# Two transformer blocks on one core: four buffers for x and for the routed weights, first loads on two queues, other cyclic orders

**Profiler page.** One profiled execution on the slowest core, in us unless ns is written; L12 is line 12 of the kernel. 1 busy time (PEld: TensorE's weight loads), 2 busy tenths in 40 slices (PEclk: granted clock), 3 DMA queues, 4 the chain that ended last, 5 costly groups with the idle time before them and its releaser, 6 DMA issues. The chain is left out here.

```text
span 605.3 us, 8369 instructions
## 1 busy us (share of the span) xinstructions
PE 474.4 (78%) x2051; PEld 291.2 (48%) x2051; DVE 387.6 (64%) x1299; ACT 287.4 (47%) x581; POOL 302.2 (50%) x357
## 2 busy tenths in 40 slices
PE   1549999964999998755988898888088779998683
PEld 0214444423767666542555555555053336666442
DVE  3059999965699856641444444444267989998862
ACT  2346777624577554311333333333125368876450
POOL 4203555562358887770354445545304675666620
PEclk9859999985799999975999999999668779999898
DMA  3999750000111111112222222211312110000011
GB/s 80 327 422 364 309 189 1 1 0 17 36 49 59 46 46 42 49 53 52 69 69 65 64 70 70 66 54 35 97 42 69 36 35 1 18 19 18 18 35 35
DMA packets 47573, 47.33 MB, mean 78 GB/s; under 512 B 6659, under 2 KB 43153, under 8 KB 45480
## 3 DMA queue, kind: packets, MB, share of 16 engines
q1 hardware_dynamic: 43176, 38.28, 19.2%
q0 software_dynamic: 4352, 8.53, 4.2%
HBM read 18.33 MB, written 28.98 MB: 78 GB/s over the span
## 5 line engine op out<-in xcount | busy, mean ns | idle before, releaser
L965 POOL DMA_INDIRECT y_rows<-work,t_to x72 | 69.9, 971 | 88.0 <-ACT work L1046 75.9
L227 PE MATMUL psum<-work,w 128*128 128x512 f32 x176 | 87.3, 623 | 12.6 <-ACT work L458 12.6
L856 POOL DMA_INDIRECT x_rows<-R,r_slot x64 | 64.4, 1007 | 19.4 <-issue 18.6
L995 PE MATMUL psum<-experts,work 128*128 x144 | 70.2, 611 | 0.0
L227 PE MATMUL psum<-mid_work,up 128*128 128x512 f32 x96 | 53.1, 685 | 7.3 <-ACT mid_work L1228 6.2
L227 PEld LDWEIGHTS psum<-work,w 128*128 128x128 f32 x176 | 34.3, 200 | 46.0 <-issue 26.2
L1007 PEld LDWEIGHTS psum<-experts,work 128*128 128x128 f32 x288 | 34.8, 191 | 44.7 <-issue 44.7
L1007 PE MATMUL psum<-experts,work 128*128 x288 | 41.4, 287 | 16.5 <-DVE work L1079 16.5
L1070 DVE TENSOR_SCALAR t_weight<-t_side 128x2 f32<-128x2 f32 x36 | 6.1, 169 | 73.2 <-ACT work L1046 73.2
L1037 ACT ACTIVATE work<-psum 128x512 f32<-128x512 f32 x36 | 21.5, 597 | 48.2 <-PE psum L995 48.2
L223 PE MATMUL psum<-ident,R 128*128 128x128 f32 x96 | 15.9, 291 | 32.3 <-DVE R L288 26.7
(11 more groups left out here) (245 smaller groups left out, 1125.2 us busy)
## 6 DMA issues: line engine op xcount, KB each, us to landing
x_rows<-fill_row SPq DMA_DIRECT2D x16, 1056.0 KB, 8.8
t_in<-x_rows SPq DMA_DIRECT2D x72, 66.0 KB, 1.8
work<-y_rows SPq DMA_DIRECT2D x16, 256.0 KB, 3.3
work<-in_L_attn_x_dram SPq DMA_DIRECT2D x8, 256.0 KB, 3.5
experts<-in_L_ffn_w_dram SPq DMA_DIRECT2D x2, 1024.0 KB, 7.6
mid_work<-in_L_attn_x_dram SPq DMA_DIRECT2D x8, 256.0 KB, 3.0
out_dram<-mid_work SPq DMA_DIRECT2D x8, 256.0 KB, 2.3
y_rows<-work,t_to POOLq DMA_INDIRECT x72, 2.3
```

Of the source, the lines that this page charges most:

```text
L227: return pe.matmul(o, weight, x, start=start, stop=stop)
L856: pool.indirect_dma_start(x_rows, bass.IndirectOffsetOnAxis(r_slot[:, b, j, n:n + 1], 0), R[:, b, j, :], None, bounds_check=EMPTY + E * P ...
L965: pool.indirect_dma_start(y_rows, bass.IndirectOffsetOnAxis(t_to[k % OUT_RING][:, i:i + 1], 0), t_out[k % OUT_RING][:, i, :], None, bounds ...
L995: m = pe.matmul(t_gu(k)[:, i, :], t_x[k % X_RING][:, i, :], expert_cols[:, bass.ds(first_col[2 * k + i], 2 * HID)], start=True, stop=True)
```

**Starting point.**

| | before |
|---|---|
| median of 3 runs | 607.45 us (607.06 to 607.54) |
| the profiled execution | 607.01 us |
| its span in the profile | 605.3 us |
| TensorE busy | 474.4 us (78%) |
| VectorE busy | 387.6 us (64%) |
| ScalarE busy | 287.4 us (47%) |
| GpSimd busy | 302.2 us (50%) |
| mean granted TensorE clock | 0.899 |

**Reference program.**

```python
def _L0_attn_ref(x, ...):              # 16 heads, DK = 4, DV = 8
    h = _ln(x, ln_w, ln_b)
    q, k, v = h @ Wq, h @ Wk, h @ Wv   # each split into heads
    gk = log_sigmoid(h @ gk_w1 @ gk_w2 + gk_b2) / 16
    # per token: S = exp(gk) * S + k (outer) v;  o = q . S
    o = _gla(q * DK ** -0.5, k, v, gk)
    g = h @ Wg
    o = _rms(o, rms_w) * (g * sigmoid(g))
    x = x + o @ Wo
    h2 = _ln(x, ln_w, ln_b)
    return x + gelu(h2 @ W1 + b1) @ W2 + b2

def _L0_ffn_ref(x, ...):               # 8 experts, top 2, one shared expert
    shared_out = (silu(xf @ sw1) * (xf @ sw3)) @ sw2
    rw, sel = top_k(xf @ router_w.T + experts_bias, 2)
    # each token: softmax(rw) weighted sum of its two experts,
    # silu(xf @ w1[e]) * (xf @ w3[e]) @ w2[e]
    return moe_out + shared_out
```

**Patch.** x of the gated attention has four buffers in place of two; the first four batches' x are asked for before the later weights. The ten first loads have four semaphores in place of one; six of them are issued by ScalarE, the rest by SyncE. The identity matrix is made first on GpSimd, which also makes `spread_k` now. A fill block is issued in twos behind an x load, after three ahead of all. In the gated attention and the middle stage the pieces of a step stand in other orders on all engines, with the batch offsets that go with them (one step more in each stage), and some semaphores are merged. In the routed stage the weights have four buffers, and VectorE's loop takes the product and the copy ahead of the small operations on the indices.

```diff
-        g_x = [tok(0), tok(1)]
+        g_x = [tok(0), tok(1), tok(23), mtok(20)]
...
-        GLA_STEPS = range(B + 4)
+        GLA_STEPS = range(B + 5)
...
         def gla_sync(sp):
-            for b in range(2, B):
-                sp.wait_ge(g_xhat_ready, at(b - 1))
-                gla_load(sp, b)
-                for n in range(3):
-                    fill_rows(sp, 3 * (b - 2) + n)
+            for n in range(3):
+                fill_rows(sp, n)
+            for b in range(B):
+                sp.wait_ge(g_xhat_ready, b + 1)
+                if b + 4 < B:
+                    gla_load(sp, b + 4)
+                for n in range(2):
+                    fill_rows(sp, 3 + 2 * b + n)
...
-        MID_STEPS = range(B + 7)
+        MID_STEPS = range(B + 8)
...
-        t_weight = [sb(f"t_weight{q}", [P, 2]) for q in range(2)]
+        t_weight = [sb(f"t_weight{q}", [P, 2]) for q in range(OUT_RING)]
...
         def routed_dve(dve):
             dve.wait_ge(tile_expert_ready, 1)
             for s in range(PAIRS + 1):
+                k = s
+                if k < PAIRS:
+                    dve.wait_ge(t_silu_ready, k + 1)
+                    dve.wait_ge(t_prod_turned, at(k - 1))
+                    dve.tensor_tensor(t_prod[k % 2][:, :, :], t_gu(k)[:, :, HID:2 * HID], t_silu[k % 2][:, :, :], ALU.mult)\
+                       .then_inc(t_prod_ready, 1)
+                k = s - 1
+                if k >= 0:
+                    dve.wait_ge(t_prod_turned, k + 1)
+                    dve.wait_ge(t_down_done, at(k - 1))
+                    dve.tensor_copy(t_turn[k % 2][:, :, :, :].rearrange("p i c t -> p (i c t)"), bank[5 + k % 2][:, :])\
+                       .then_inc(t_turn_ready, 1)
                 k = s
                 if k < PAIRS:
...
                     dve.wait_ge(t_side_ready, k + 1)
-                    dve.wait_ge(t_out_ready, at(k - 1))
-                    dve.tensor_scalar(t_weight[k % 2][:, :], t_side[k % 2][:, :], -1.0, 0.5, ALU.mult, ALU.add).then_inc(t_weight_ready, 1)
-                    dve.wait_ge(t_silu_ready, k + 1)
-                    dve.wait_ge(t_prod_turned, at(k - 1))
-                    dve.tensor_tensor(t_prod[k % 2][:, :, :], t_gu(k)[:, :, HID:2 * HID], t_silu[k % 2][:, :, :], ALU.mult)\
-                       .then_inc(t_prod_ready, 1)
-                k = s - 1
-                if k >= 0:
-                    dve.wait_ge(t_prod_turned, k + 1)
-                    dve.wait_ge(t_down_done, at(k - 1))
-                    dve.tensor_copy(t_turn[k % 2][:, :, :, :].rearrange("p i c t -> p (i c t)"), bank[5 + k % 2][:, :])\
-                       .then_inc(t_turn_ready, 1)
+                    dve.wait_ge(t_out_ready, at(k - OUT_RING + 1))
+                    dve.tensor_scalar(t_weight[k % OUT_RING][:, :], t_side[k % 2][:, :], -1.0, 0.5, ALU.mult, ALU.add)\
+                       .then_inc(t_weight_ready, 1)
...
             gla_load(sp, 0)
-            with nc.allow_non_contiguous_dma(reason="a few hundred bias values, one to a partition"):
-                for dst, src in EARLY:
-                    sp.dma_start(dst, src).then_inc(early, 16)
-            gla_load(sp, 1)
-            sp.wait_ge(const_made, 2)
+            for dst, src in GATE_W:
+                sp.dma_start(dst, src).then_inc(gate_w_in, 16)
+            for dst, src in VALUES:
+                sp.dma_start(dst, src).then_inc(values_in, 16)
+            for b in range(1, 4):
+                gla_load(sp, b)
+            sp.wait_ge(pool_chain, 9)
...
         @block.scalar
         def _(act):
+            with nc.allow_non_contiguous_dma(reason="a few hundred bias values, one to a partition"):
+                for dst, src in KEYS:
+                    act.dma_start(dst, src).then_inc(keys_in, 16)
+                for dst, src in COLUMNS:
+                    act.dma_start(dst, src).then_inc(columns_in, 16)
             act.preload_act_table_set("natural_log_exp_and_others")
-            act.wait_ge(early, 16 * len(EARLY))
-            act.wait_ge(pool_chain, 14)
+            act.wait_ge(pool_chain, 13)
...
         @block.tensor
         def _(pe):
-            pe.wait_ge(const_made, 3)
-            pe.wait_ge(early, 16 * len(EARLY))
+            pe.wait_ge(const_made, 2)
+            pe.wait_ge(gate_w_in, 16 * len(GATE_W))
             pe.transpose(bank[0][0:LOWR, 0:P], gkw1[:, :], ident[:, :]).then_inc(prep_pe, 1)
             pe.wait_ge(prep_dve, 1)
             pe.matmul(bank[1][:, 0:HK], gkw1_t[:, :], gkw2[:, :], start=True, stop=True).then_inc(prep_pe, 1)
-            pe.wait_ge(prep_dve, 3)
```

More of the change, by code:

```diff
@@ L164, in build @@
         fill_made = sem("fill_made")
-        early = sem("early_weights")
+        gate_w_in = sem("gate_w_in")
+        columns_in = sem("columns_in")
+        keys_in = sem("keys_in")
+        values_in = sem("values_in")
+        spread_made = sem("spread_made")
         late_in = sem("late_weights")
@@ L433, in gla_act @@
+            if there(b):
+                dve.wait_ge(g_k_done, 4 * b + 2)
+                dve.wait_ge(g_v_ready, b + 1)
+                dve.tensor_tensor(g_kv[3][:, :], bank[7][:, :], g_v[:, :], ALU.mult).then_inc(g_kv_ready, 1)
             b = s
             if there(b):
-                act.wait_ge(g_moments_ready, b + 1)
-                act.activation(g_lnvar[:, :], g_moments[:, :, 1], ACT.Ln, bias=eps_row[:, 0:1]).then_inc(g_lnvar_ready, 1)
-                act.wait_ge(g_lnvar_ready, b + 1)
@@ L444, in gla_act @@
+            b = s - 2
+            if there(b):
+                dve.wait_ge(g_k_done, 4 * b + 3)
+                dve.tensor_tensor(g_kv[2][:, :], bank[6][:, :], g_v[:, :], ALU.mult).then_inc(g_kv_ready, 1)
+                dve.wait_ge(g_k_done, 4 * b + 4)
+                dve.tensor_tensor(g_kv[1][:, :], bank[5][:, :], g_v[:, :], ALU.mult).then_inc(g_kv_ready, 1)
+        def gla_act(act, s):
+            b = s - 3
             if there(b):
@@ L446, in gla_act @@
                 act.activation(g_v[:, :], bank[1][:, :], ACT.Copy).then_inc(g_v_ready, 1)
+            b = s - 1
+            if there(b):
+                act.wait_ge(g_rstd_ready, 2 * b + 1)
+                act.activation(g_rstd[:, :], g_lnvar[:, :], ACT.Exp, scale=-0.5).then_inc(g_rstd_ready, 1)
+            b = s - 3
+            if there(b):
                 act.wait_ge(g_ls_ready, b + 1)
-                act.activation(g_dec[:, :], g_ls[:, :], ACT.Exp, scale=1.0 / GATE_NORM).then_inc(g_dec_ready, 1)
-                act.wait_ge(g_dec_ready, b + 1)
+                act.activation(g_dec[:, :], g_ls[:, :], ACT.Exp, scale=1.0 / GATE_NORM).then_inc(g_hi_ready, 1)
+                act.wait_ge(g_hi_ready, 2 * b + 1)
+                act.wait_ge(g_spread_done, 4 * b)
                 act.activation(g_parts[:, :], g_dec[:, :], ACT.Copy).then_inc(g_hi_ready, 1)
+            b = s - 5
+            if there(b):
+                act.wait_ge(g_o_ready, b + 1)
+                act.activation(g_sq[:, :], g_o[b % 2][:, :], ACT.Square).then_inc(g_sq_ready, 1)
+            b = s - 2
+            if there(b):
+                if b == 0:
+                    act.wait_ge(columns_in, 16 * len(COLUMNS))
+                act.wait_ge(g_turned, b + 1)
+                act.wait_ge(g_q_done, at(4 * (b - 1)))
+                act.activation(g_h[b % 2][:, :], bank[0][:, :], ACT.Identity, bias=ln_b[:, :], scale=ln_w[:, :])\
+                   .then_inc(g_h_ready, 1)
+            b = s - 1
+            if there(b):
+                act.wait_ge(g_shift_ready, b + 1)
+                for j in range(TILES):
+                    i = act.activation(g_xhat[b % 2][:, j, :], g_x[b % 4][:, j, :], ACT.Identity,
+                                       bias=g_shift[:, j:j + 1], scale=g_rstd[:, j:j + 1])
+                i.then_inc(g_xhat_ready, 1)
             b = s - 3
@@ L454, in gla_act @@
                 act.activation(gate[:, b, :], bank[3][:, :], ACT.Copy).then_inc(g_gate_ready, 1)
[L455 to L467, removed]
+            b = s - 2
             if there(b):
                 act.wait_ge(g_gk_done, b + 1)
[L470 to L478, removed]
+                act.activation(g_log[:, :], bank[2][:, :], ACT.Abs, bias=gk_b[:, :]).then_inc(g_log_ready, 1)
                 act.activation(g_z[:, :], bank[2][:, :], ACT.Identity, bias=gk_b[:, :]).then_inc(g_z_ready, 1)
-            b = s - 3
+                act.wait_ge(g_log_ready, 3 * b + 1)
+                act.activation(g_log[:, :], g_log[:, :], ACT.Exp, scale=-1.0).then_inc(g_log_ready, 1)
+            b = s - 5
             if there(b):
@@ L483, in gla_act @@
                 act.wait_ge(g_rms_ready, b)
-                act.activation(g_r[:, :], bank[1][:, :], ACT.Ln, bias=eps_row[:, 0:1]).then_inc(g_ln_ready, 1)
+                act.activation(g_r[:, :], bank[1][:, :], ACT.Ln, bias=eps_row[:, 0:1]).then_inc(g_r_ready, 1)
+            b = s - 2
+            if there(b):
+                act.wait_ge(g_log_ready, 3 * b + 2)
```

(177 more changed lines are left out.)

333 lines of the change are left out of this document (96 added, 237 removed).

**Effect.** Run time went down by 6.7%.

The changed kernel takes 566.3 us (median, 565.28 to 566.72) against 607.25 us (605.7 to 607.54) for the kernel before in the same session: a ratio of 0.9328, 95% interval 0.9308 to 0.9348, so 41 us less. The profiled span went from 605.3 to 564.5 us, its mean granted clock from 0.899 to 0.913.

What follows compares the result with a forecast made beforehand. TensorE was taken to set the full gated-attention step and to be about 90% busy in the routed experts and 19 of 20 us mid-middle stage. The sum was 607.4 - 20 - 13 - 1 = 573 us, range 559 to 588.

Steps and rivals of the forecast that it cites:

- gated attention: First stage, 0 to about 130 us: starting waits and low clock shrink with four x buffers, x loaded before weights; 20 us gain.
- middle stage: 140 to about 270 us: TensorE busy 19 of 20 us except at its ends; reordering gains 1 us, least certain.
- routed term: Routed experts, about 285 to 440 us: TensorE's 16.5 us wait for VectorE's copy should nearly vanish; 13 us gain.
- TensorE waits: Gated attention's beginning: TensorE loses 11.77 and 3.64 us to late x of batches two and three; 15.4 us counted as gain.
- low clock: Gated attention's beginning: TensorE's clock is granted at 0.50 while it starves; some 4 us of gain.
- earlier start: Gated attention: TensorE first runs at 8.22 us, waiting for the last of ten weight loads; about 5 us of gain.
- 4 us given back: Gated attention: some 4 us lost, as the fifth x may land late behind three fills and the pipeline is deeper.
- steady step: Gated attention once full: TensorE busy without a gap sets about 10.4 us a batch; a new order takes nothing from it.
- feared case: First two stages: new cyclic orders add 4 us wait per step, 64 us over 16 batches, giving 637 us; slower 0.05.

**Why the prediction was right, and which terms were off.**

The forecast was 573 us for a measured 566.3: 34 us of gain, of which 20 in the gated attention, 13 in the routed experts and 1 in the middle stage. It named both causes, but in the wrong order of size, and the sum came out near in part by luck: the routed term was 10.5 us too small, the gated attention's 4.6 us too large, and the two errors offset each other.

The main cause of the outcome is the routed experts: that stage went from 157.3 to 133.8 us, 23.5 of the 40.8 us, because the small multiplication that makes a pair's routed weight no longer holds up the product behind it while it waits for ScalarE's output of an earlier pair. It is shown by two runs: the new order of VectorE's loop alone brought the stage to 134.0 us, four weight buffers alone to 134.6 us. Either takes that wait off the path; the second adds nothing to the first. The second cause is that x of batches three and four (two and three, counted from zero, in the forecast) no longer queues behind 4 MB of later weights and the fill rows; with that part alone the gated attention took 128.9 in place of 140.0 us, and without it, all else changed, 139.2 us.

**The routed term: right mechanism, wrong size (13 us forecast, 23.5 measured).** The forecast took TensorE's listed wait for the copy, 16.5 us over 36 pairs, and left a rest. That wait is an idle time counted from the modelled end of the matmul before it. In the rows, the groups of four are the products with the experts' first weights, the groups of eight those with the second, and in between stand two groups of transposes. One pair in the kernel before, TensorE's timeline:

```profile
322.12 1.88 PE L995 MATMUL psum<-experts,work 128*128 x4
324.42 1.15 PE L1007 MATMUL psum<-experts,work 128*128 x8 [0.43 <-DVE work L1079]
325.41 0.38 PE L983 MATMUL psum<-ident,t_in 128*128 128x128 f32 x2
325.63 0.60 PE L1019 MATMUL psum<-ident,work 128*128 128x128 f32 x4
326.07 1.88 PE L995 MATMUL psum<-experts,work 128*128 x4
```

and in the changed kernel:

```profile
292.69 1.88 PE L1014 MATMUL psum<-experts,work 128*128 x4
294.41 1.05 PE L1026 MATMUL psum<-experts,work 128*128 x8
295.30 0.38 PE L1002 MATMUL psum<-ident,t_in 128*128 128x128 f32 x2
295.52 0.60 PE L1038 MATMUL psum<-ident,work 128*128 128x128 f32 x4
295.96 1.88 PE L1014 MATMUL psum<-experts,work 128*128 x4
```

What held the group of eight in the kernel before is a ring through three engines. Ahead of the group of eight at 324.42 us stand these rows:

```profile
320.47 1.15 PE L1007 MATMUL psum<-experts,work 128*128 x8 [0.42 <-DVE work L1079]
...
321.68 0.60 PE L1019 MATMUL psum<-ident,work 128*128 128x128 f32 x4
321.88 0.38 ACT L1028 ACTIVATE work<-psum 128x256 f32<-128x256 f32 x1 [1.20 <-PE psum L983]
322.16 0.62 ACT L1046 ACTIVATE work<-psum,t_weight 128x128 f32<-128x128 f32 x2
322.88 0.17 DVE L1070 TENSOR_SCALAR t_weight<-t_side 128x2 f32<-128x2 f32 x1 [2.23 <-ACT work L1046]
322.99 0.69 DVE L1073 TENSOR_TENSOR work<-psum,work 128x512 f32<-128x512 f32 x1
323.60 0.68 DVE L1079 COPY work<-psum 128x512 f32<-128x512 f32 x1
```

ScalarE's output (L1046) needs the group of eight before it and stands behind ScalarE's copy of transposed rows (L1028), the weight (L1070) waits for the output, the product (L1073) and the copy (L1079) stand behind the weight, and the next group of eight waits for the copy: 3.95 us from one group of eight to the next (320.47 to 324.42). The copy starts 1.92 us after the transposes that it reads (321.68); in the changed kernel it starts 0.64 us after them (295.52):

```profile
296.16 0.69 DVE L1082 COPY work<-psum 128x512 f32<-128x512 f32 x1 [0.22 <-PE psum L1038]
```

The new order takes the product and the copy out of this ring, and more buffers take the wait for the output out of it, so either is enough.

The size is another matter. The group of four shows 1.88 us in both, but without a wait the next group starts 1.72 us after it (294.41 - 292.69), not 1.88; with the wait it starts after 2.30 us. So the wait costs 0.58 us a pair, of which the page lists 0.42 to 0.43. Besides, the group of eight behind the gap takes 0.10 us longer (1.15 against 1.05). The period falls from 3.95 to 3.27 us. Over the stage: 14.8 us of listed idle time gone (16.5 - 1.7), 3.3 us of busy time of the group of eight (41.4 - 38.1), and about 5.4 us of overlap (0.16 us for some 34 pairs, an estimate from these rows): 23.5. The Trainium skill's page "Perfetto Trace Analysis", section "Identifying the Most-Contended Engine", warns that the busy share of matmuls is no good measure of how close TensorE is to its limit, because pipelined instructions look smaller in the trace. This trace agrees with the warning, but here the shown time was the larger one: 1.88 us for a group of four where the next group starts after 1.72.

**The gated attention: right mechanism, too large (20 us forecast, 15.4 measured).** The forecast added 15.4 us of TensorE waits, 4 us of low clock and 5 us of earlier start, less 4 us given back. The traces have one number for the start: the first scan comes 20.8 us earlier (42.74 to 21.96 us), not 24.4; no run separates the low clock's share of it. Counting by the first scan of each batch, from the first batch to the second the changed kernel then takes 3.9 us more than the kernel before (16.96 against 13.03), for the fifth x; the forecast's 4 us were meant for this and the deeper pipeline together. From the second to the eighth it takes 1.6 us more (70.57 against 69.01), and 0.1 us less to the end: 20.8 - 3.9 - 1.6 + 0.1 = 15.4. That the fifth x was indeed what held the stage is shown by putting its load ahead of the first fill blocks (the stage ended 2.3 us earlier) and then moving GpSimd's bias operations one step earlier as well (3.5 us more, 118.9 us in all). So a late fifth x, with the operations that stood behind it, cost 5.7 us where the forecast gave back 4 for it and the deeper pipeline.

**The early start: 5 us forecast as a term of its own, but its worth hangs on the x loads.** Split waits, two queues and new orders gained 0.9 us of the stage without the early x, though TensorE began at 4.88 in place of 8.22 us; on top of the early x they gained 4.3 us (128.9 to 124.6), near the forecast's 5, though the new orders are in that number too. In these runs the start paid only where what came after it did not wait for a late x anyway. The Trainium skill's page "DMA: Bandwidth & Descriptors", section "Issuing engines are not separate DMA queues", says that starting transfers from several engines saves only the time to issue them, as all run on the same 16 DMA engines; no run here changes the second queue alone, but the 0.9 us for it, the split waits and the orders together do not speak against that.

**The middle stage: 1 us forecast, 1.9 measured, and by the traces TensorE was not what ended it.** The forecast took TensorE as busy for 19 of 20 us there; over the whole stage TensorE was busy for 111.1 of 137.5 us in the kernel before. The stage ends with GpSimd, whose 64 scatter instructions bring the rows to their experts; the last of them, before and after:

```profile
270.73 0.97 POOL L856 DMA_INDIRECT x_rows<-R,r_slot  x1 [0.30 <-issue]
```

```profile
253.33 0.97 POOL L872 DMA_INDIRECT x_rows<-R,r_slot  x1 [0.30 <-issue]
```

TensorE's first transpose of the routed rows follows 6.8 and 6.9 us later (277.50 and 260.19), and ahead of it TensorE had been idle for 9.60 us before and for 15.14 in the changed kernel: it was done earlier and won nothing by that. From the first to the last scatter start four kernels with the old code take 94.4 to 94.6 us and four with the new 90.8 to 90.9, with 18 and 14 of GpSimd's small norm operations in between in the two kernels compared here; the first scatter stands 34.3 to 36.3 us into the stage with the old code and 37.8 to 38.5 with the new. So the new orders make that train 3.6 us shorter and start it some 1.5 us later. The stage as a whole took 135.7 to 138.5 us and 135.5 to 136.2; no run changed it alone, and none tests this reading.

**The steady step was misread, at no cost to the sum.** The forecast gave 10.4 us a batch, from the last steps, in which the pieces of later batches are missing. In full steps, from the first scan of one batch to that of the next, it is 11.94, 11.95 and 11.95 us before (55.77 to 91.61) and 12.04, 11.90, 11.66 and 11.97 after (51.13 to 98.70): the claim that no new order shortens it by much held. That TensorE sets it is not shown: in the kernel before, VectorE too is listed as busy for the whole of these steps. In the changed kernel VectorE is idle for 0.5 to 1.7 us in each and TensorE for 0.05 or less, which speaks for TensorE. The feared case, new waits of 4 us in every step of the first two stages and 637 us, did not come.

**What to carry to other kernels.**

Price a wait on TensorE by the distance from one group's start to the next, with and without the wait, and not by the listed idle time: here the stage gave 23.5 us for a listed 16.5. Look for a small instruction that waits for another engine in the middle of a loop: here moving it to the end of the step did as much as more buffers for it. When a transfer is put ahead in a queue, ask which one is now the first to be late, and what stands on the other engines behind that wait.

**What was not expected of the hardware.**

A group of eight small matmuls takes 1.15 us behind a gap of 0.43 us and 1.05 us without one, at the same granted clock of 1.00; the traces do not say why. GpSimd's subtraction on a single partition (1 x 1024 elements) takes 2.37 us, longer than its addition on all 128 partitions with half as many elements in each (128 x 512, 1.27 us). In these two the time goes with the length of the row and not with the amount of data, and so a bias row of one partition could hold up a stage; the operation counts as well, since a cast of 128 x 1024 took 1.04 us.
